# Additive attention in a four-layer attention and feed-forward stack: VectorE joins the two channel halves of every second pair of groups, third normalisation spread out

**Profile.** How to read it: one execution, slowest core, us unless ns; L and a number is a source line. 1 busy time by engine, 2 the same in 40 slices (tenths; PEclk the granted TensorE clock), 3 DMA queues, 4 the chain that set the end, 5 groups by cost and what they waited for, 6 DMA issues and landing times.

```text
span 1645.8 us, 23602 instructions
## 1 busy us (share of the span) xinstructions
PE 1429.8 (87%) x7864; PEld 1089.2 (66%) x7864; DVE 1066.8 (65%) x2403; ACT 850.2 (52%) x1583; POOL 374.4 (23%) x310
## 2 busy tenths in 40 slices
PE   6799968999987799877889999899899796699975
PEld 5677856888876698765335556565556684588942
DVE  4688866765676577622665766565655556699966
ACT  1466643222212555422987896786785112455575
POOL 1344343222221365411010000000000000266610
PEclk9899989999999899988999999999999899799998
DMA  8433120000000200040000000000000001000001
GB/s 251 156 78 77 31 103 1 1 1 0 0 0 1 76 1 0 9 177 0 1 1 1 1 1 1 1 1 1 1 1 0 1 1 56 0 1 1 0 1 52
DMA packets 33402, 44.60 MB, mean 27 GB/s; under 512 B 11779, under 2 KB 29317, under 8 KB 30758
## 3 DMA queue, kind: packets, MB, share of 16 engines
q1 hardware_dynamic: 33318, 43.51, 8.0%
HBM read 41.41 MB, written 2.10 MB: 26 GB/s over the span
## 4 chain that ended last, share of the span: by engine, by line
PE 42%; issue 27%; DVE 17%; ACT 8%; POOL 5%; DVEq 1%; POOLq 0%; DMA 0%; ACTq 0%; SPq 0%
PE psum L281 8%; PE psum L282 7%; PE psum L283 7%; PE psum L1869 4%; PE psum L1918 4%; POOL f_h_lo L1429 3%; PE psum L1848 3%; PE psum L693 2%; DVE a_sm L779 2%; ACT a_ring L1959 2%; DVE a_sc L823 1%; ACT a_ring L1966 1%; PE psum L711 1%; ACT a_pr L1030 1%; PE psum L1858 1%
## 5 line engine op out<-in xcount | busy, mean ns | idle before, releaser
L1966 ACT ACTIVATE a_ring<-a_fT,a_txt 128x512 f32<-128x512 f32 x306 | 194.2, 712 | 2.8 <-PE psum L1869 2.8
L2149 DVE TENSOR_SCALAR a_ring<-a_fT,a_txt 128x512 f32<-128x512 f32 x310 | 128.8, 482 | 86.0 <-PE psum L1869 85.5
L1959 ACT ACTIVATE a_ring<-a_ring 128x2048 f32<-128x2048 f32 (+1 forms) x80 | 146.8, 1855 | 32.9 <-DVE a_ring L2149 32.6
L1869 PE MATMUL psum<-a_ring,a_wide 128*32 128x512 f32 x1232 | 153.5, 602 | 8.5 <-ACT a_ring L1959 6.5
L1053 POOL TENSOR_TENSOR a_pr<-a_pr,a_rs 128x1232 f32<-128x1232 f32 x48 | 108.0, 2250 | 201.7 <-DVE a_rs L783 201.7
L2015 POOL TENSOR_TENSOR rstd<-ve,mhalf 128x4 f32<-128x4 f32 x12 | 13.0, 1085 | 553.7 <-DVE ve L2104 553.7
L281 PE MATMUL psum<-a_A,a_lnT 128*128 (+2 forms) x288 | 115.9, 402 | 20.8 <-DVE a_lnT_lo L834 20.1
L1918 PE MATMUL psum<-f_wd,m_h 128*128 128x256 f32 x512 | 121.1, 379 | 0.3 <-DVE x L2229 0.2
L936 ACT ACTIVATE a_pT<-psum 128x512 fp32r<-128x512 f32 (+1 forms) x144 | 65.4, 487 | 95.1 <-PE psum L693 94.6
L281 PE MATMUL psum<-a_VO,a_pT 128*128 (+1 forms) x320 | 95.1, 297 | 14.6 <-DVE a_pT_lo L768 12.9
L1918 PEld LDWEIGHTS psum<-f_wd,m_h 128*128 128x128 f32 x512 | 96.8, 189 | 16.4 <-issue 0.6
(11 more groups left out here) (327 smaller groups left out, 3736.8 us busy)
## 6 DMA issues: line engine op xcount, KB each, us to landing
a_fs<-in_fside SPq DMA_DIRECT2D x8, 1232.0 KB, 7.1
a_mk<-in_mask SPq DMA_DIRECT2D x4, 616.0 KB, 9.1
a_wk<-in_a_Wk SPq DMA_DIRECT2D x2, 1024.0 KB, 4.9
a_wv<-in_a_Wv SPq DMA_DIRECT2D x2, 1024.0 KB, 7.3
a_wqT<-in_a_WqT SPq DMA_DIRECT2D x2, 1024.0 KB, 9.3
a_wo<-in_a_Wo SPq DMA_DIRECT2D x2, 1024.0 KB, 11.2
x<-in_x SPq DMA_DIRECT2D x2, 1024.0 KB, 13.7
f_wg<-in_f_wg SPq DMA_DIRECT2D x1, 2048.0 KB, 8.5
```

The costliest lines, as they stand in the source:

```text
L1869: ins = eng.matmul(bank(RHO)[32 * q:32 * q + 32], wide[:, e, 31 - r:63 - r], ring[i % RING][:, q, :], start=k == 0, stop=r == last and e = ...
L1959: eng.activation(to[:, 0:len(ts), :], to[:, 0:len(ts), :], ACT.Tanh).then_inc(tanh_done, 1)
L1966: ins = eng.activation(to[:, q, :], fT[c % 2][:, e, :], ACT.Tanh, bias=txt[:, e, col:col + 1])
L2149: ins = eng.tensor_scalar(ring[i % RING][:, q, :], fT[c % 2][:, e, :], txt[:, e, col:col + 1], None, ALU.add)
```

**Old kernel.**

| | before |
|---|---|
| time, median of 3 runs | 1650.44 us (1647.56 to 1653.11) |
| profiled execution: time, span | 1647.74 us, 1645.8 us |
| granted TensorE clock, mean over the span | 0.951 |
| busy share of the span: TensorE, VectorE, ScalarE, GpSimd | 87%, 65%, 52%, 23% |
| `rho` matmuls (L1869) | 1232 instructions, 153.5 us busy, from 787.2 to 1262.0 us |
| tanh over a whole buffer (L1959) | 80 instructions, 146.8 us busy |
| tanh with the addition as bias (L1966) | 306 instructions, 194.2 us busy |
| addition ahead of the tanh (L2149) | 310 instructions, 128.8 us busy |

**Task.**

```python
x = x + _L2_xattn_ref(_layernorm(x), mask, ctx_1024, q_masks, Ws, W, w, b, Wcw, bcw, Wcb, bcb)
x = x + _L2_ffn_ref(_layernorm(x), Wg, Wu, Wd, Wr, temperature)

def _L2_xattn_ref(features, masks, textual_features, q_masks, Ws, W, w, b, Wcw, bcw, Wcb, bcb):
    txt_proj = einsum('btd,de->bte', textual_features, Ws)
    feat_proj = einsum('bfd,de->bfe', features, W)
    h = tanh(txt_proj[:, None, :, :] + feat_proj[:, :, None, :] + b)   # b x f x t x 256
    rho = einsum('bftd,d->bft', h, w[:, 0])
    rho = rho + (1.0 - q_masks)[:, None, :] * NEG
    att = softmax(rho, axis=-1)
    txt_h = einsum('bft,btd->bfd', att, textual_features)
    w_s = tanh(einsum('bfd,od->bfo', txt_h, Wcw) + bcw)
    b_s = tanh(einsum('bfd,od->bfo', txt_h, Wcb) + bcb)
    return w_s * features + b_s
```

**Patch.** In chunks 1 to 3, for every second pair of groups (`halves_joined`: groups 2 and 3, 6 and 7, ...), VectorE takes the two tanh results of the same text positions and computes `two = one * (w0 / w1) + two`, in place in the second buffer. TensorE then multiplies the joined buffer by the column w1 alone, and one `rho` stands for both groups. The ratio w0 / w1 per partition is made once, ahead of the stage; a w1 too small is lifted to 1e-20, in the table too. The addition ahead of a group whose buffer comes from a joined pair moves half a position later in the order. The steps of the third normalisation, of the feed-forward behind it, of the logits and of the last two down products of each chunk get other places.

```diff
@@ middle
+            sign, ratio = R("a2_sign", [P, 1]), R("a2_ratio", [P, 1])
...
+            def halves_joined(c, k):
+                return c >= 1 and k // 2 % 2 == 1
+
...
             def F3(c):
-                return 40 * (c + 1) + 8
+                return 40 * (c + 1) + 9.6
...
                 for k in range(NGR):
                     if ahead_of_tanh(c, k):
-                        put(A + k - 1.5, "pre", c, k)
+                        put(A + k - (1.0 if k >= RING and halves_joined(c, k - RING) else 1.5), "pre", c, k)
                     put(A + k, "tanh", c, k)
-                    put(A + (k | 1) + 1.2 + (0.9 if k < 2 else 0) + 0.01 * (k % 2), "rho", c, k)
+                    if not halves_joined(c, k):
+                        put(A + (k | 1) + 1.2 + (0.9 if k < 2 else 0) + 0.01 * (k % 2), "rho", c, k)
+                    elif k % 2:
+                        put(A + k + 1.0, "join", c, k)
+                        put(A + k + 1.8, "rho", c, k)
...
-                put_normalise(3, c, A + 5.4, 0.5)
-                put(A + 7.4, "logits", c)
-                put(A + 7.6, "tanh_logits", c)
+                put_normalise(3, c, A + 5.0, 1.1)
+                put(A + 9.2, "logits", c)
+                put(A + 9.4, "tanh_logits", c)
                 for m in range(NG3):
                     at = F3(c) + 2.5 * m
                     put(at, "up3", c, m)
                     put(at + 1.0, "act3", c, m)
                     put(at + 1.3, "mul3", c, m)
-                    put(at + 5.1, "down3", c, m)
+                    put(at + {NG3 - 2: 3.2, NG3 - 1: 1.6}.get(m, 5.1), "down3", c, m)
...
@@ pe
                     elif name == "rho":
                         e, r, ts = group(k)
                         i = NGR * c + k
-                        eng.wait_ge(tanh_done, i + 1)
+                        if halves_joined(c, k):
+                            eng.wait_ge(joined, join_no[c, k] + 1)
+                        else:
+                            eng.wait_ge(tanh_done, i + 1)
...
-                        ins.then_inc(rho_done, 1)
+                        ins.then_inc(rho_done, 2 if halves_joined(c, k) else 1)
@@ dve
+                w = [wide[:, e, 31:32] for e in range(KT)]
+                step(eng.tensor_scalar(sign[:], w[1], 0.0, -2.0, ALU.is_lt, ALU.mult))
+                step(eng.tensor_scalar(sign[:], sign[:], 1.0, None, ALU.add))
+                step(eng.tensor_tensor(ratio[:], w[1], sign[:], ALU.mult))
+                step(eng.tensor_scalar(ratio[:], ratio[:], 1e-20, None, ALU.max))
+                step(eng.tensor_tensor(w[1], ratio[:], sign[:], ALU.mult))
+                step(eng.reciprocal(ratio[:], w[1]))
+                step(eng.tensor_tensor(ratio[:], ratio[:], w[0], ALU.mult))
...
+                    elif name == "join":
+                        e, r, ts = group(k)
+                        i = NGR * c + k
+                        one, two = (ring[j % RING][:, 0:len(ts), :] for j in (i - 1, i))
+                        eng.wait_ge(tanh_done, i + 1)
+                        eng.scalar_tensor_tensor(out=two, in0=one, scalar=ratio[:], in1=two, op0=ALU.mult, op1=ALU.add).then_inc(joined, 1)
```

More of the change, by code:

```diff
@@ L1775, in middle @@
             pre_no = {s: i for e in ("gpsimd", "vector") for i, s in enumerate((c, k) for name, c, k in order if name == "pre" and adder(c, k) == e)}
+            join_no = {s: i for i, s in enumerate((c, k) for name, c, k in order if name == "join")}
+            joined = sem("a2_joined")
             turns = [(c, k) for name, c, k in order if name == "turn" and k[1] == KT - 1]
```

**Predicted.** TensorE was taken as the limit where the change acts. From 1650 us, 13 kept of 27 and 3 at the borders came off and 2 were added, 1636 us; the forecast was 1637 us, range 1620 to 1656.

**Outcome.** Run time went up by 0.91%.

| | before | after |
|---|---|---|
| time, median | 1650.74 us (1647.56 to 1653.11) | 1666.12 us (1664.07 to 1667.85) |
| ratio | | 1.0091, 95% interval 1.0074 to 1.0108 |
| profiled span | 1645.8 us | 1662.3 us |
| the stage from 886 us to its last matmul | 481.9 us | 496.1 us |
| TensorE idle in it | 29.1 us | 58.5 us |

The kernel became 15 us slower. 14 us of it lie in the stretch from 886 us, just ahead of the first join, to the end of the stage.

The account below looks back on a forecast made before the run.

Parts of the forecast that it names:

- TensorE sets the pace, a rho group is worth 0.91 us.: Where the change acts, TensorE is busy all 50 us; dropping 30 rho groups saves 27 us of it.
- A join takes 2.3 us, 69 us in all.: On VectorE, 30 added joins of 128x2048, estimated from the same form at 1024 and 512 columns.
- VectorE does this in place of waiting for free buffers.: VectorE had spent 54 us waiting for rho to free a buffer; the joins' 69 us would replace waiting.
- The loop from one joined rho to the next is 8.2 to 9.8 us out of some 10.: Two tanh, join and rho take about 8.2 us, 9.8 with an addition first, of some 10 for four groups.
- Half of the 27 us is kept.: ScalarE at times lacks a free buffer and TensorE a joined one, so 13 us of the gain stays.
- The later feed-forward fills 3 us at the borders.: Starting later, it leaves TensorE more old-chunk work, filling 3 us of idle time over three chunk borders.
- The longer chain at a chunk's end and the seven steps, 2 us.: The chain at a chunk's end and seven small steps ahead of the stage add about 2 us.
- The strongest way to slower: a join that waits for its tanh holds VectorE and makes mul3 late; 1665 us.: TensorE loses 1.4 us per joined pair, ending at 1665 us; slower in general had a chance of 0.19.

**Why the prediction was wrong.**

The forecast was 1637 us, 13 us faster; measured were 1666.12 against 1650.74 us, ratio 1.0091 (1.0074 to 1.0108), outside the range of 1620 to 1656.

**The main cause.** Leaving out 30 of 120 rho groups is worth 32 us: with them left out, no join in their place and everything else as changed, the kernel took 1618.21 us, against 1650.06 us with only the order changed. The joins take back 48 us (1666.12 against 1618.21). A join stands between the tanh of ScalarE and the rho of TensorE, in the program order of a VectorE that also feeds both engines elsewhere. The two sides of it were measured apart: a join over one column (213 ns), with all of its waits, cost 9 us; 63 us of VectorE work at the joins' places that nobody waits for cost 23 us; both together, 48 us, which is 16 more than their sum. (By the ratios to the kernel before, the three are 7, 23 and 46 us.) In the trace this is TensorE's idle time in the stage, up from 22.1 us with no join to 58.5 us, 31.5 of it ended by a join and 13.4 by additions of expert outputs (7.1 with no join), and 10.6 us more for the same matmuls at a mean clock of 0.95 for 0.98.

**"TensorE sets the pace, a rho group is worth 0.91 us."** Right. The 30 groups came to 32 us with joins left out, 1.07 us each, a little over the 27 us that the trace of before gave; their own busy time fell by 26.8 us. ScalarE at 44.4 of 50 us was no ceiling yet.

**"A join takes 2.3 us, 69 us in all."** Right: 2346 ns for a full pair and 1812 ns for a short one, 67 us. The estimate went from two-input operations over 512 and 1024 columns by their length. The Trainium skill, "VectorE: DVE Perf Modes", section "The perf-mode tier table (the rule you actually need)", has 2293 ns for a float32 `tensor_tensor` over 2048 elements in SBUF, in its 1x tier; the trace agrees within 53 ns for this `scalar_tensor_tensor`.

**"VectorE does this in place of waiting for free buffers."** Wrong. Before, VectorE waited 54 us for rho to free a buffer, in one stretch of 350 us; that looked like spare time for the joins. But that wait was slack of an addition, and at other moments VectorE's output was what TensorE and ScalarE needed next. VectorE work that no rho waits for cost 23 us although VectorE stayed at 357 of 472 us. The waits moved: ScalarE's for additions were 18.2 us with no join, 32.0 us with this work aside and 40.9 us after the whole change (24.4 us before).

**"The loop from one joined rho to the next is 8.2 to 9.8 us out of some 10."** Right in its parts. The trace has one from 1104.08 to 1113.80 us, 9.7 us: rho, addition 1.67, tanh 1.92, tanh 2.54, join 2.35, rho, with TensorE idle 2.23 us at its end. With a join over a quarter of the columns the same wait was 0.63 us.

**"Half of the 27 us is kept."** This is the step that failed. The loss was guessed as half the gain, and so could never exceed it, though the prediction itself had a loop with almost no slack and VectorE at 92% of the shortened stretch. The loss by the joins was 48 us and not 13.5, though VectorE was busy for only 72% of the stage (357.8 of 496.1 us): its share was not what ran out. The guess left out that TensorE works in program order: a late rho holds up matmuls that are ready, and 13 of the 15 waits for joins were 1.5 to 4.2 us long. At one place the pair's tanh ended at 1072.83 us, VectorE came to the join at 1075.58, and TensorE stood still for 3.87 us in front of up products whose banks had been free since 1070.82. The Trainium skill, "TensorE: Matmul & The Clock Gate", section "Part 3: Packing small matmuls — row/col tiling", says that matmuls are a "strict FIFO, no reordering"; the trace agrees, in that the up products started only behind the late rho.

**"The later feed-forward fills 3 us at the borders."** Not settled alone, and too small with the joins. The new places by themselves, with the seven steps still in the kernel, gave 1650.06 us (0.9996, 0.9986 to 1.0006); 3 us less and up to 2 us more for the steps and the longer chain would lie within that interval. In the trace the stage from 886 us was 2.8 us shorter (479.1 us for 481.9), and TensorE's idle time in it 22.4 us for 29.1. With the joins and the old places the kernel took 1703.20 us, so that they are worth 37 us there; TensorE's waits for joins are 52.0 us with the old places and 31.5 with the new. VectorE's border work was in the joins' way, and part of it stayed there. With joins only from group 12 of a chunk on, the kernel took 1652.63 us; the nine joins ahead of it cost about 2.6 us each and the other 21 about 1.2 us, an estimate that credits each spared rho with 1.07 us.

**The longer chain at a chunk's end and the seven steps, 2 us.** Not tried by themselves. The seven steps are 0.15 to 0.17 us each in the trace, 1.3 us from first to last, and they are in the 1650.06 us of the kernel with only the order changed.

**"The strongest way to slower: a join that waits for its tanh holds VectorE and makes mul3 late; 1665 us."** The time was nearly the one measured, by luck: the mechanism was not this one. VectorE waited 4.6 us in all for a tanh, and no matmul wait of the stage was ended by a mul3; only weight loads waited for it, 6.0 us in eight pieces. It is the join that is late, behind other work of VectorE, and the rho behind it.

Open: how the 16 us that dependence and time cost together beyond their sum split into late joins, late additions and the clock; and whether other places for the rho or a fifth buffer would give some of it back. Neither was tried.

**What to carry to other kernels.**

When work is moved from the engine that sets the pace to one with spare time, ask first where it stands: on the path that feeds the pacing engine, a busy share far below 100% can already be too much (VectorE went from 61% to 72% of the stage here), and each late delivery holds up everything behind it in program order. Price such a move by leaving the new work out (the gain), by leaving its length out (the dependence) and by putting its length aside (the load); here the two costs measured apart came to 32 us, and together they were 48. An engine's wait for a free buffer is spare time only if nothing that it does later in its order is needed sooner.

**What the runs showed of the hardware.**

- A wait cost TensorE more than its length, by the clock. After an idle time of 5.47 us eight instructions of a down product took 3.75 us at a granted clock of 0.51, where they take 1.89 us at 1.00. After the wait of 3.87 us for a join the matmuls of the next 3.3 us ran at a granted clock of 0.55. Over the stage the same matmuls took 427.0 us busy with 22.1 us of waits (mean clock 0.98) and 437.6 us with 58.5 us of waits (0.95).
- A `scalar_tensor_tensor` in float32 took 213 ns for one column, 745 ns for 512, 1812 ns for 1536 and 2346 ns for 2048; over 64 partitions in place of 128, 512 columns took 752 ns, so that the partitions left out saved nothing.
